# TensorE turns Q and K one behind the other, ahead of two attention runs

## Chip, cores, metric

One core of one Trainium2 chip. The metric is device time in microseconds from the start to the end of one execution; the table gives a median of three.

## The reference, cut to what matters

The input is `x` of 8 sequences x 256 tokens x 128 features. Each half of a block normalises `x`, scales and shifts it by factors made from a second input, applies a sub-network and adds the result, scaled, to `x`. The first sub-network is an attention with 8 heads. The second is a stack of six layers, and most of the time lies there:

```python
for i in range(6):
    x = attn_layer(shift_tokens(x), Wqkv[i], q_scale[i], k_scale[i], Wo[i]) + x
    x = ffn_layer(shift_tokens(x), ln_g[i], ln_b[i], W1[i], b1[i], W2[i], b2[i]) + x
```

`attn_layer` projects to Q, K and V with 16 heads of 64, divides Q and K by their norms, scales and rotates them (rotary tables), lets each window of 32 queries see its own and the previous window, takes a softmax, multiplies with V and projects back to 128. `ffn_layer` is a normalisation, a gated GELU with 341 hidden features and a projection back. All is float32.

## The kernel before

**Slots.** The six layers over 8 sequences make 48 *slots*, `slot(g)` for g from 0 to 47. A sequence has 256 tokens, so a slot has two halves of 128 tokens, m = 0 (even) and m = 1; `n = 2 * pair + m` counts halves. The work is software-pipelined: slot g takes the scores of sequence g, the attention runs and the output projection of sequence g - 1, the mean and variance of the feed-forward of g - 2, its gates, values and down projection of g - 3 (`LAG`), and the projections to Q, K and V of g + 1.

**Engines.** Each engine has its own program, written by hand in its own `slot(g)`, and works through it in order. They meet at semaphores alone: a counter that one instruction raises (`then_inc`) and another engine awaits (`wait_ge`). `CREDIT` is added to counters at the start so that a loop can wait for work of slots that never were. For TensorE a group of matmuls may stand behind several waits; these are instructions of their own in its stream, with sums of the loop variable where it is one.

**Words.** A *turn* (`turn_q`, `turn_k`, `turn_p`, `turn_o`) is 16 transposes (`turn`, L704, tiles of 64x128), which bring Q, K, the probabilities or the attention's output into the layout that the next product wants. An *attention run*, `attend(pair, m, g)` (L945, tiles of 64x32), multiplies the probabilities of half m with V for one half of the heads, g = 0 or 1: 32 matmuls in the code, which the trace records as 64. ScalarE copies each turn's result out of PSUM: `copy_q` (L1274), `copy_k` (L1283), `copy_p` (L1304); `copy_v` (L1289) does it for the projection to V. VectorE takes what attention runs leave (`normalise`: reciprocal L1704, product L1707), and applies the rotary tables (`rope_products`, L1665). SyncE moves V to the layout of the attention runs with DMAs (L374); it waits for the count of `attended`.

**PSUM.** There are eight banks, all in use many times per slot. The Q turn of the even half writes banks 2 and 3, the K turn banks 4 and 5, the first attention run 0 and 1, the second 6 and 7, the turn of the probabilities of the odd half 2 and 3. `project_out(g - 1)` (L970) accumulates in bank 4 over the end of slot g; its last piece is the last work of TensorE in a slot, right behind `down_parted` (L1055 to L1057), which writes bank 1. VectorE reads these two at the end of its slot, in this order: `add` (L1737) from bank 1, raising `f_done`, and `residual` (L1715) from bank 4, raising `att_done`. Then it goes on to the norms (L1679).

**The waits around the change.** The even K turn waits for K to be scaled and for `residual` of the slot before; the even Q turn waits for Q to be scaled and for `copy_v`; the first attention run waits for moved V, copied probabilities, two readings of Q's bank and `add`; the second for `k_read`, two waits, and `f_log`; the odd turn of the probabilities for `centred`, `exped` and `q_copied`:

```python
# turn_k(pair, 0)
pe.wait_ge(s["k_scaled"], CREDIT + n + 1)
pe.wait_ge(s["att_done"], CREDIT + pair - 1)
# attend(pair, 0, 1): k_read(n + 3), then f_log
pe.wait_ge(s["roped"], CREDIT + 4 * n + 4)
pe.wait_ge(s["squared"], CREDIT + 2 * n + 2)
pe.wait_ge(s["f_log"], CREDIT + pair - 1)
# VectorE, end of slot(g): ahead of norms(g + 1, 1)
add(g - LAG)
residual(g - 1)
```

The odd half's turns stand in a row (`turn_q`, `turn_k`, `turn_p`). In five slots ScalarE rounds weights of the next layer shortly ahead of `copy_v` (`after == 6`). `add` starts with slot 3.

Of the kernel before, what the change touches and what calls it, by code (L numbers as in the profile page):

```python
# [71 lines left out]
def build(nc, xT, w1s, w2s, w3T, woT, cT, wmod, wqkv, scales, wo, params, w1, w2, consts, out):  # L72
    with ExitStack() as ctx:
# [568 lines left out]
        def _(pe):  # L642
# [55 lines left out]
            def turn(bank, c, src):  # L698

                width = src.shape[1]
                for t in range(2):
                    r = slice(64 * t, 64 * t + 64)
                    mm = pe.transpose(ps[0:width, bank + t, 64 * c:64 * c + 64], src[r], ident[r, r],  # L704
                                      tile_position=(64 * t, 0))
                return mm
# [84 lines left out]
            def q(pair, m):  # L791

                n = 2 * pair + m
                pe.wait_ge(s["x_split"], CREDIT + 2 * n + 2)
                pe.wait_ge(s["wq_ready"], CREDIT + n + 1)
                if m:
                    pe.wait_ge(s["o_normed"], CREDIT + 2 * n - 6)
                else:
                    pe.wait_ge(s["p_copied"], CREDIT + n - 2)
                project_in(m, 0, 2 * Q_PAIR[m]).then_inc(s["q_proj"], 1)  # L800
# [27 lines left out]
            def q_read(n):  # L828

                pe.wait_ge(s["roped"], CREDIT + 4 * n + 2)  # L830
                pe.wait_ge(s["squared"], CREDIT + 2 * n + 1)
# [5 lines left out]
            def turn_k(pair, m, ff=True):  # L837

                n = 2 * pair + m
                pe.wait_ge(s["k_scaled"], CREDIT + n + 1)  # L840
                if m == 0:
                    pe.wait_ge(s["att_done"], CREDIT + pair - 1)
                elif ff:
                    pe.wait_ge(s["f_prod"], CREDIT + 3 * (pair - LAG) + 3)
                else:
                    q_read(n + 1)
                pe.sem_inc(s["pe_waited"], 1)
                for c in range(H // 2):
                    mm = turn(2 * KT_PAIR[m], c, t_cos[:, m, 1, P * c:P * c + P])
                mm.then_inc(s["k_turned"], 1)  # L850

            def turn_q(pair, m, ff=True):

                n = 2 * pair + m
                pe.wait_ge(s["q_scaled"], CREDIT + n + 1)
                if m == 0:
                    pe.wait_ge(s["v_copied"], CREDIT + n + 1)
                elif ff:
                    pe.wait_ge(s["f_gated"], CREDIT + 3 * (pair - LAG) + 3)
                    pe.wait_ge(s["f_centred"], CREDIT + pair - 1)  # L860
                else:
                    pe.wait_ge(s["o_copied"], CREDIT + n - 2)
                pe.sem_inc(s["pe_waited"], 1)
                for c in range(H // 2):
                    mm = turn(2 * QT_PAIR[m], c, t_cos[:, m, 0, P * c:P * c + P])
                mm.then_inc(s["q_turned"], 1)
# [36 lines left out]
            def turn_p(pair, m, bank=None):  # L903

                n = 2 * pair + m
                pe.wait_ge(s["centred"], CREDIT + 2 * n + 2)
                pe.wait_ge(s["exped"], CREDIT + 2 * n + 2)
                if bank is None:
                    bank = 2 * PT_PAIR[m]
                    if m:  # L910
                        pe.wait_ge(s["q_copied"], CREDIT + n + 2)
                    elif not isinstance(pair, int) or pair < SLOTS - 1:
                        k_read(n + 2)
                pe.sem_inc(s["pe_waited"], 1)
                for h in range(H // 2):
                    mm = turn(bank, h, s_sb[:, h // 4, 2 * (h % 4):2 * (h % 4) + 2, :].rearrange("p c k -> p (c k)"))
                mm.then_inc(s["p_turned"], 1)

            def attend(pair, m, g, bank=None):

                n = 2 * pair + m
                if g == 0:
                    pe.wait_ge(s["v_moved"], CREDIT + 16 * (18 * pair + 8 + 10 * m))
                    pe.wait_ge(s["p_copied"], CREDIT + n + 1)
                if bank is None:
                    bank = 2 * A_PAIR[m][g]
                    if m:
                        if g == 0:
                            pe.wait_ge(s["v_copied"], CREDIT + n + 3)  # L930
                        else:
                            pe.wait_ge(s["o_normed"], CREDIT + 2 * n + 1)
                    elif g == 0:
                        q_read(n + 3)
                        pe.wait_ge(s["f_done"], CREDIT + pair - 2)
                    else:
                        k_read(n + 3)
                        pe.wait_ge(s["f_log"], CREDIT + pair - 1)
                pe.sem_inc(s["pe_waited"], 1)
                for hh in range(4):  # L940
                    for w in range(4):
                        for c in range(2):
                            r = slice(D * c, D * c + D)
                            h = 4 * g + hh
                            mm = pe.matmul(ps[W * w:W * w + W, bank + c, ON * hh:ON * hh + ON],  # L945
                                           p_t[r, h, W * w:W * w + W], v_sb[r, m, w, VD * h:VD * h + ON],
                                           start=True, stop=True, skip_group_check=True,
                                           tile_position=(D * c, W * w))
                mm.then_inc(s["attended"], 1)

            def turn_o(pair, m, bank=None):

                n = 2 * pair + m
                pe.wait_ge(s["o_normed"], CREDIT + 2 * n + 2)
                if bank is None:
                    bank = 2 * OT_PAIR[m]
                    if m:
                        pe.wait_ge(s["p_copied"], CREDIT + n + 2)
                pe.sem_inc(s["pe_waited"], 1)
                for c in range(H // 2):  # L960
                    mm = turn(bank, c, o_n[:, P * c:P * c + P])
                mm.then_inc(s["o_turned"], 1)
# [96 lines left out]

            def slot(g, att=True, norm=True, ff=True, ahead=True):  # L1060
                turn_q(g, 0)
                if att:
                    attend(g - 1, 0, 0)
                turn_k(g, 0)
                if att:
                    attend(g - 1, 0, 1)
                    turn_p(g - 1, 1)
                scores(g, 0, 0)
                scores(g, 0, 1, att=att)
                if att:  # L1070
                    turn_o(g - 1, 0)
                if ahead:
                    q(g + 1, 0)
                if ff:
                    gates_01(g - LAG)
                if ahead:
                    k(g + 1, 0)
                if ff:
                    gate_2(g - LAG)
                v(g, 1)  # L1080
                if ff:
                    values(g - LAG, ahead)
                if norm:
                    pe.wait_ge(s["f_gated"], CREDIT + 3 * (g - LAG) + 3)
                    mean_of_parts("f_x_parted", g - 2, 6, "f_mean")

                if att:
                    attend(g - 1, 1, 0)
                turn_q(g, 1, ff)
                turn_k(g, 1, ff)  # L1090
                turn_p(g, 0)
                if att:
                    attend(g - 1, 1, 1)
                scores(g, 1, 0)
                scores(g, 1, 1)
                if att:
                    turn_o(g - 1, 1)
                if ahead:
                    if not att:
                        pe.wait_ge(s["v_copied"], CREDIT + 2 * g + 2)  # L1100
                    q(g + 1, 1)
                    k(g + 1, 1)
                    if norm:
                        pe.wait_ge(s["centred"], CREDIT + 4 * g + 4)
                        variance(g - 2, 2)
                    if att:
                        project_out(g - 1, end=7)
                    if norm:
                        pe.wait_ge(s["f_log"], CREDIT + g - 1)
                    v(g + 1, 0)  # L1110
                    if ff:
                        q_read(2 * g + 3)
                        down_parted(g - LAG)
                    if att:
                        project_out(g - 1, first=7)
# [13 lines left out]
            g = SLOTS - 1  # L1129
# [782 lines left out]
```

## Time and profile before

| what | value |
|---|---|
| median of 3 runs | 1628.8 us (1627.74 to 1629.36) |
| the profiled execution (its span) | 1632.7 us |
| TensorE busy | 1552.3 us, 95% |
| VectorE busy | 1304.2 us, 80% |
| ScalarE busy | 1293.2 us, 79% |
| GpSimd busy | 1234.2 us, 76% |
| HBM | 12 GB/s over the span |

PE is TensorE's matmuls, PEld its weight loads, DVE VectorE, ACT ScalarE, POOL GpSimd, SPq the DMA queue of SyncE. A busy time counts from an instruction's start to its end. TensorE overlaps its matmuls, so that starts say more than ends there; the end of a matmul is modelled. In a timeline, neighbouring instructions of one line are merged, with their count. "issue" in the chain is time in which an engine waited for nothing that the profile shows. Waits and register work of an engine are not counted as busy.

### The profile page before, as it was taken

What the parts mean: (1) busy time and instruction counts of PE and PEld (TensorE: products, weight loads), DVE (VectorE), ACT (ScalarE), POOL (GpSimd) and SP (SyncE); (2) the same over time, 40 slices, a digit from 0 to 9 for tenths busy, and PEclk for the clock granted to TensorE, in tenths of its full rate; (3) what the DMA queues carried; (4) which work ended last, traced back from release to release, by engine and by line L of the source; (5) the groups of instructions that cost most, each with busy time, mean ns of one, the idle gap of its engine ahead of it and who ended that gap; (6) DMA issues with size and microseconds to landing.
All of it is one profiled execution on the core that took longest, in us unless ns stands there. A gap on an engine that the chain in (4) does not pass through costs nothing.

```text
span 1632.7 us, 90368 instructions
## 1 busy us (share of the span) xinstructions
PE 1552.3 (95%) x37082; PEld 1272.7 (78%) x37082; DVE 1304.2 (80%) x1945; ACT 1293.2 (79%) x2058; POOL 1234.2 (76%) x954
## 2 busy tenths in 40 slices
PE   7898789999999999999999999999999999999986
PEld 3575578888888888888888888888888888888865
DVE  5475768888888888888888888888888888888853
ACT  5596558889788888887888888888888897887863
POOL 2201857888988889889889888889888889888841
PEclk9798799999999999999999999999999999999999
DMA  3000224332334223324233243322342223322221
GB/s 129 1 0 1 50 52 114 75 72 52 77 88 117 67 61 74 93 61 113 69 75 72 75 112 77 75 68 56 93 118 67 67 62 75 93 63 69 69 61 43
DMA packets 75873, 116.75 MB, mean 72 GB/s; under 512 B 17310, under 2 KB 27292, under 8 KB 74908
## 3 DMA queue, kind: packets, MB, share of 16 engines
q1 hardware_dynamic: 75804, 115.99, 28.4%
q8 instruction: 24, 0.39, 0.1%
q14 instruction: 45, 0.37, 0.1%
HBM read 19.04 MB, written 1.05 MB: 12 GB/s over the span
## 4 chain that ended last, share of the span: by engine, by line
PE 94%; issue 3%; DVE 1%; ACT 1%; POOL 0%; DMA 0%; SPq 0%; DVEq 0%; ACTq 0%; POOLq 0%
PE ps L704 17%; PE ps L970 10%; PE ps L945 9%; PE ps L821 9%; PE ps L896 9%; PE ps L824 8%; PE ps L825 8%; PE ps L889 3%; PE ps L992 3%; PE ps L693 2%; PE ps L994 2%; PE ps L993 2%; PE ps L981 1%; PE ps L725 1%; PE ps L1057 1%
## 5 line engine op out<-in xcount | busy, mean ns | idle before, releaser
L467 POOL TENSOR_TENSOR arena<-arena 128x1024 f32<-128x1024 f32 x192 | 457.5, 2383 | 43.6 <-DVE arena L1669 30.1
L476 POOL TENSOR_TENSOR arena<-arena,rnorm 128x1024 f32<-128x1024 f32 x192 | 362.0, 1907 | 83.7 <-ACT rnorm L1267 83.1
L704 PE MATMUL ps<-cst,arena 64*128 64x64 f32 x6656 | 290.2, 230 | 28.9 <-issue 7.5
L704 PEld LDWEIGHTS ps<-cst,arena 64*128 64x128 f32 x6656 | 248.2, 140 | 86.7 <-issue 73.0
L1256 ACT ACTIVATE arena<-ps 128x1024 f32<-128x1024 f32 x192 | 197.1, 1026 | 105.8 <-DVE arena L1669 104.6
L1665 DVE TENSOR_TENSOR arena<-ps,rope 128x1024 f32<-128x1024 f32 x192 | 233.6, 1217 | 22.0 <-PE ps L825 20.9
L1669 DVE TENSOR_TENSOR arena<-ps,rope 128x1024 f32<-128x1024 f32 x192 | 233.1, 1214 | 0.0
L824 PE MATMUL ps<-wqkv_lo,x_hi 128*128 128x512 f32 x576 | 228.8, 397 | 0.0
L825 PE MATMUL ps<-wqkv_hi,x_hi 128*128 128x512 f32 x576 | 228.2, 396 | 0.0
L1679 DVE TENSOR_REDUCE norm<-arena 128x16 f32<-128x1024 f32 x192 | 224.4, 1209 | 0.3 <-ACT arena L1256 0.2
L821 PE MATMUL ps<-wqkv_hi,x_lo 128*128 128x512 f32 x576 | 201.1, 431 | 0.7 <-issue 0.6
L970 PE MATMUL ps<-arena,wo_sb 128*128 128x256 f32 x768 | 182.7, 381 | 2.4 <-ACT arena L1312 2.4
L896 PE MATMUL ps<-k_t,arena 64*32 64x64 f32 x12288 | 167.9, 226 | 4.8 <-issue 4.8
L945 PE MATMUL ps<-v_sb,arena 64*32 64x66 f32 x12288 | 167.1, 227 | 3.5 <-issue 3.2
L970 PEld LDWEIGHTS ps<-arena,wo_sb 128*128 128x128 f32 x768 | 142.9, 191 | 20.7 <-ACT arena L1312 2.8
L896 PEld LDWEIGHTS ps<-k_t,arena 64*32 64x32 f32 x12288 | 135.9, 106 | 29.1 <-issue 6.2
L945 PEld LDWEIGHTS ps<-v_sb,arena 64*32 64x32 f32 x12288 | 136.2, 106 | 21.5 <-issue 4.3
L1695 DVE TENSOR_TENSOR arena<-ps,rmax 128x512 f32<-128x512 f32 x192 | 132.7, 691 | 14.4
L1707 DVE TENSOR_TENSOR arena<-ps,rden 128x512 f32<-128x512 f32 x192 | 132.7, 691 | 14.4
L1691 DVE TENSOR_REDUCE rmax<-ps 128x8 f32<-128x512 f32 x192 | 130.7, 681 | 10.5 <-PE ps L896 10.4
L824 PEld LDWEIGHTS ps<-wqkv_lo,x_hi 128*128 128x128 f32 x576 | 109.2, 190 | 26.6
L825 PEld LDWEIGHTS ps<-wqkv_hi,x_hi 128*128 128x128 f32 x576 | 109.0, 189 | 26.2
(162 smaller groups left out, 2987.9 us busy)
## 6 DMA issues: line engine op xcount, KB each, us to landing
v_sb<-v_nat SPq DMA_DIRECT2D x576, 130.0 KB
v_sb<-v_nat SPq DMA_DIRECT2D x192, 65.0 KB
wqkv_sb<-wqkv SPq DMA_DIRECT2D x6, 1536.0 KB, 6.5
v_sb<-v_sb SPq DMA_DIRECT2D x96, 65.0 KB
wo_sb<-wo SPq DMA_DIRECT2D x6, 512.0 KB, 3.8
w_sb<-w SPq DMA_DIRECT2D x6, 341.0 KB
x<-xT SPq DMA_DIRECT2D x1, 1024.0 KB, 5.3
scl<-scales SPq DMA_DIRECT2D x6, 128.0 KB, 6.2
```

What stands on the lines that cost most here:

```text
L467: pool.tensor_tensor(t_cos[:, m, j, :], t_cos[:, m, j, :], t_sin[:, j, :], ALU.add)\
L476: pool.tensor_tensor(x, x, rnorm[:, H * j:H * j + H].unsqueeze(2).to_broadcast([P, H, D]), ALU.mult).then_inc(s[done], 1)
L704: mm = pe.transpose(ps[0:width, bank + t, 64 * c:64 * c + 64], src[r], ident[r, r], tile_position=(64 * t, 0))
L821: pe.matmul(ps[:, bank + c, :], x_lo[:, m, :], wqkv_hi[:, w], start=True, stop=False)
L824: pe.matmul(ps[:, bank + c, :], x_hi[:, m, :], wqkv_lo[:, w], start=False, stop=False)
L825: mm = pe.matmul(ps[:, bank + c, :], x_hi[:, m, :], wqkv_hi[:, w], start=False, stop=True)
L896: mm = pe.matmul(ps[W * w:W * w + W, bank + c, SPAN * hh:SPAN * hh + SPAN], q_t[r, 4 * g + hh, W * w:W * w + W], k_t[r, 4 * g + hh, P * m ...
L945: mm = pe.matmul(ps[W * w:W * w + W, bank + c, ON * hh:ON * hh + ON], p_t[r, h, W * w:W * w + W], v_sb[r, m, w, VD * h:VD * h + ON], start ...
L970: mm = pe.matmul(ps[:, bank, 0:N], wo_sb[:, c, :], o_t[:, c, :], start=(c == 0), stop=(c == H // 2 - 1), skip_group_check=True)
L1665: dve.tensor_tensor(t_cos[:, m, j, :].rearrange("p (h d) -> p h d", h=H), src.rearrange("p a (h d) -> p (a h) d", h=8), tc.unsqueeze(1).to ...
L1669: dve.tensor_tensor(t_sin[:, j, :].rearrange("p (h s d) -> p h s d", h=H, s=2), src.rearrange("p a (h s d) -> p (a h) s d", h=8, s=2)[:, : ...
L1679: dve.tensor_reduce(norm2[:, H * j:H * j + H, 0], sq[:, j, :].rearrange("p (h d) -> p h d", h=H), AX.X, ALU.add).then_inc(s["normed"], 1)
```

## The change

TensorE's slot began with the Q turn, the first attention run, the K turn, the second attention run and the turn of the probabilities. It now begins with the Q turn, the K turn, both attention runs and the turn of the probabilities. Each group keeps its waits, its banks and its matmuls; nothing changes on the other engines.

```diff
--- before.py
+++ after.py
@@ -1059,10 +1059,9 @@
 
             def slot(g, att=True, norm=True, ff=True, ahead=True):
                 turn_q(g, 0)
+                turn_k(g, 0)
                 if att:
                     attend(g - 1, 0, 0)
-                turn_k(g, 0)
-                if att:
                     attend(g - 1, 0, 1)
                     turn_p(g - 1, 1)
                 scores(g, 0, 0)
```

## Rows read from the trace of the kernel before

**Rows 1.** The page: first line, granted clock by slice, shares of the chain.
```profile
span 1632.7 us, 90368 instructions
...
PEclk9798799999999999999999999999999999999999
...
PE 94%; issue 3%; DVE 1%; ACT 1%; POOL 0%; DMA 0%; SPq 0%; DVEq 0%; ACTq 0%; POOLq 0%
```

**Rows 2.** Timeline of TensorE, head of one slot: start, us, instruction, count.
```profile
1211.39 0.71 PE L704 MATMUL ps<-cst,arena 64*128 64x64 f32 x16
1212.09 0.86 PE L945 MATMUL ps<-v_sb,arena 64*32 64x66 f32 x64
1212.88 0.72 PE L704 MATMUL ps<-cst,arena 64*128 64x64 f32 x16
1213.52 0.86 PE L945 MATMUL ps<-v_sb,arena 64*32 64x66 f32 x64
1214.50 0.71 PE L704 MATMUL ps<-cst,arena 64*128 64x64 f32 x16
1215.14 0.30 PE L889 MATMUL ps<-mask_bf,ident_bf 64*64 64x256 bf16 x4
```

**Rows 3.** Timeline of VectorE, same slot; in brackets the idle time before.
```profile
1211.28 0.48 DVE L1737 SCALAR_TENSOR_TENSOR h<-ps,par,h 128x256 f32 x1 [2.78 <-PE ps L1057]
1211.71 0.42 DVE L1715 TENSOR_TENSOR h<-ps,h 128x256 f32 x1
...
1214.93 0.21 DVE L1704 RECIPROCAL rden<-ps 128x8 f32<-128x8 f32 x1 [0.29 <-issue]
...
1219.71 1.22 DVE L1665 TENSOR_TENSOR arena<-ps,rope 128x1024 f32<-128x1024 f32 x1 [0.18 <-PE ps L825]
```

**Rows 4.** Timeline of TensorE, second half of another slot.
```profile
812.81 0.87 PE L945 MATMUL ps<-v_sb,arena 64*32 64x66 f32 x64
813.75 1.92 PE L704 MATMUL ps<-cst,arena 64*128 64x64 f32 x48
815.60 0.86 PE L945 MATMUL ps<-v_sb,arena 64*32 64x66 f32 x64
```

**Rows 5.** Timeline of all engines, a head behind the rounding of weights.
```profile
857.02 1.02 ACT L1289 ACTIVATE v_nat<-ps 128x1024 f32<-128x1024 f32 x1
...
858.14 0.71 PE L704 MATMUL ps<-cst,arena 64*128 64x64 f32 x16
...
858.28 0.43 DVE L1715 TENSOR_TENSOR h<-ps,h 128x256 f32 x1
...
858.88 0.85 PE L945 MATMUL ps<-v_sb,arena 64*32 64x66 f32 x64
...
861.29 0.71 PE L704 MATMUL ps<-cst,arena 64*128 64x64 f32 x16
```

**Rows 6.** Waits: who waited for whom, us in total, times, longest.
```profile
DVE h L1737 <- PE ps L1057: 122.3, 44, 3.1
```

**Rows 7.** Timeline of all engines, head of the slot with index 3.
```profile
269.75 0.71 PE L704 MATMUL ps<-cst,arena 64*128 64x64 f32 x16
269.85 0.42 DVE L1715 TENSOR_TENSOR h<-ps,h 128x256 f32<-128x256 f32 x1 [3.06 <-PE ps L970]
...
270.40 0.85 PE L945 MATMUL ps<-v_sb,arena 64*32 64x66 f32 x64
...
272.80 0.71 PE L704 MATMUL ps<-cst,arena 64*128 64x64 f32 x16
```

**Rows 8.** The page's costliest groups: busy us, mean ns of one | idle before.
```profile
L945 PE MATMUL ps<-v_sb,arena 64*32 64x66 f32 x12288 | 167.1, 227 | 3.5 <-issue 3.2
```

**Rows 9.** Timeline of ScalarE, the slot of rows 2.
```profile
1212.14 1.03 ACT L1274 ACTIVATE arena<-ps 128x1024 f32<-128x1024 f32 x1
...
1215.25 1.02 ACT L1304 ACTIVATE arena<-ps 128x1024 f32<-128x1024 f32 x1 [0.58 <-PE ps L704]
```

**Rows 10.** Timeline of SyncE's queue, the same slot: its time of issuing.
```profile
1214.42 5.05 SPq L374 DMA_DIRECT2D v_sb<-v_nat  x8
```

## The prediction

> **What bounds the kernel.** I read the page first: a span of 1632.7 us, and the chain that ended last is TensorE for 94% and "issue" for 3%; each other engine has 1% or less of it. The granted clock is at its full level, 2.4 GHz, from the sixth slice on [rows 1]. So there is one question: how far apart does TensorE start its groups of matmuls, before and after? What it loses at one place comes back only if one of its later waits is for something that TensorE itself does not pace.
>
> Then I read the timeline of one slot's head, engine by engine. On TensorE, from start to start [rows 2]: from the Q turn to the first attention run 0.70 us (1211.39 to 1212.09), to the K turn 0.79, to the second run 0.64, to the turn of the probabilities 0.98, together 3.11 us. 0.64 later the scores begin.
>
> The row that matters is on VectorE [rows 3]. `residual` (L1715) starts at 1211.71, behind `add` (L1737), and ends at 1212.13, which is 0.74 us after the start of the Q turn. The K turn of the even half may begin only when this instruction has raised `att_done`: `turn_k(g, 0)` writes banks 4 and 5, and `residual` still reads bank 4. Before the change the K turn starts at 1212.88, 0.75 us later than that. The first attention run covers the wait entirely.
>
> **The change, part by part.** Nothing is added or taken away: 16 transposes move ahead of 64 recorded matmuls, each group with its waits. No DMA issue moves with them. Four distances change or could.
>
> Q turn to K turn. The undisturbed distance I take from the second half of a slot, where three turns stand in a row: the attention run behind them starts 1.85 us after the first, 0.62 a turn [rows 4]. A turn ahead of an attention run takes 0.64 to 0.70, so standing side by side saves turns next to nothing. But now the K turn meets `residual`, which ends at 0.74. From an engine's end to TensorE's start I add 0.10, from the place where a copy visibly holds the Q turn back: the V copy ends at 858.04, the Q turn starts at 858.14 [rows 5]. That gives 0.84 instead of 0.64, a stall of 0.20 us. VectorE can't be earlier: `add` has waited 2.78 us for TensorE's L1057 of the slot before [rows 3], and it does so 44 times, 122.3 us in all [rows 6]. Both instructions keep their place behind TensorE.
>
> K turn to first attention run. Behind a Q turn it was 0.70 here, 0.65 in an early slot, 0.74 where the Q turn itself had waited [rows 2, 5, 7]. I take 0.70.
>
> First to second attention run. The trace has no such pair. The starts of one run's own matmuls lie within 0.64 (0.87 of busy time less 0.23 for the last one [rows 4, 8]): the lower bound. Behind a run the K turn came after 0.79, the turn of Q in the second half after 0.94, the turn of the probabilities after 0.98 [rows 2, 4]. What tells them apart? Not data: the Q copy on which the last one waits had ended at 1213.17, 1.33 us ahead of it [rows 9]. I think it is the waits that the engine must work through: the K turn has two, the other two groups three each. The second attention run has three as well (two in `k_read`, with sums of the loop variable, and `f_log`), and so far they lay behind a turn, where 0.64 shows nothing of them. I take 0.95 and keep 0.64 and 0.98 as ends.
>
> Second run to the turn of the probabilities: the same pair as before, 0.98.
>
> A usual slot then takes 0.84 + 0.70 + 0.95 + 0.98 = 3.47 us against 3.11: 0.36 more.
>
> How many slots? The attention of the slot before runs in 47 of the 48. In 44 of them `add` stands ahead of `residual` [rows 6]. In five of these (ScalarE rounds weights of the next layer ahead of the V copy) the Q turn is late, as at 858.14: `residual` ends at 858.71, so the K turn comes 0.67 after the Q turn, and the head takes 0.67 + 0.70 + 0.95 + 0.98 = 3.30 instead of the 3.15 up to 861.29, 0.15 more [rows 5]. In the first three there is no `add`; `residual` ends at 270.27 in one of them, 0.52 after the Q turn, and holds nothing: 0.64 + 0.70 + 0.95 + 0.97 = 3.26 instead of 3.05, 0.21 more [rows 7]. So 39 x 0.36 + 5 x 0.15 + 3 x 0.21 = 14.0 + 0.8 + 0.6 = 15.4 us. That makes the profiled execution 1648; its span is 3.9 us above the median of the runs shown (1628.8), and from the median I come to 1644.
>
> **Who waits behind it, and whether it comes back.** Behind the waiting K turn stands all of TensorE's queue. VectorE does not feel the later attention: its reciprocal of the first run starts at 1214.93, behind the norms [rows 3], and by the sum the last matmul of that run starts by 1211.39 + 0.84 + 0.70 + 0.64 = 1213.57. ScalarE can copy K earlier, but its next copy waits for the turn of the probabilities in any case (0.58 idle before it [rows 9]); it and what follows up to the gates are 0.36 later too. The scores gain nothing from an earlier K: today they follow the turn of the probabilities at 0.64, the distance of a turn without a wait [rows 2]. SyncE's move of V waits for the second run, starts at 1214.42 and issues for 5.05 us [rows 10]; its reader is the V copy of the slot's second half, behind a projection that is 0.36 later as well. VectorE's rope starts on TensorE's word (0.18 idle for L825 [rows 3]). Every later wait that I find moves along with TensorE; nothing gives the 0.36 back.
>
> **Rivals.** (a) The second attention run follows the first more closely than a turn does. At 0.79, the K turn's distance, a usual slot loses 0.20, the five late ones nothing, the first three 0.05: 8 us, 1637. At 0.64 it is a loss of 0.05 in usual slots and a gain of 0.16 in five and of 0.10 in three: some +1 us, 1630. For it: the two runs have the same tile shape. Against: three waits, and the groups with three that we see behind a run come at 0.94 and 0.98. The turn of the probabilities, 0.34 behind the run's own 0.64 with its copy ready for 1.33 us, speaks against it here.
>
> (b) Faster: the tile shapes. Before, the head changes four times between the 64x128 tiles of turns and the 64x32 tiles of attention; after, twice. The 0.79 to the K turn is 0.15 over the run's own 0.64, which looks like such a price. If `residual` held nothing and both pairs ran on, the head would be 0.64 + 0.65 + 0.64 + 0.98 = 2.91, 0.20 less in 47 slots: 9 us, 1619. It decides only if `att_done` comes 0.20 us sooner than it does, and the second run within 0.84 of the first; the 0.62 of turns in a row and the row of `residual` speak against it. "TensorEngine Tiling (Array Packing)" of the Trainium skill, section "Tiling Modes", says that changing the tiling mode drains the engine; at 0.15 a drain, two saved would be 0.30 a slot, 14 us, 1615 if nothing were lost elsewhere.
>
> (c) The loss is there, but a later wait absorbs it: 1629. Against: the idle times above all end on TensorE's word.
>
> (d) The register work of the first run no longer fits behind a K turn that has itself waited, as at 858.14 or worse, and the second run takes 0.98 or more: 0.5 us a slot in 44, 1651.
>
> **Chances.** Forecast 0.58; (a) 0.22, a quarter of it within 0.2% (3.3 us: less than that a measurement here can't tell from no change); (b) 0.06; (c) 0.06; (d) 0.08. Slower: 0.58 + 0.08 + three quarters of (a), 0.83. Same: 0.05 + 0.06 = 0.11. Faster: 0.06. The range goes from 1634, a distance of 0.73 between the runs (39 x 0.14 = 5.5 us), to 1651, which is (d).
>
> **What would show it.** The K turn starts 0.84 us after the Q turn, some 0.1 after `residual` ends; if it starts at 0.64, the stall is wrong. The second run starts 0.95 after the first; 0.64 or 0.79 is (a). From the Q turn to the turn of the probabilities it is 3.47; VectorE's idle time ahead of rope grows from 0.18 by as much. If the head is longer and the distance between two Q turns is not, it is (c).

## The result and the profile after

Before: median 1629.08 us (1627.74 to 1634.86, four runs). Changed: 1647.73 us (1645.21 to 1651.25, four runs). Ratio 1.0109, 95% interval 1.0086 to 1.0133: slower by 18.65 us, where 15.4 was the sum and 1644 the forecast.

The page of the changed kernel, its span and its chain of waits. Against [rows 1] the chain is still TensorE's; issue and VectorE have each gained a point:

```profile
span 1645.1 us, 90368 instructions
...
PE 91%; issue 4%; DVE 2%; ACT 1%; POOL 0%; DVEq 0%; DMA 0%; SPq 0%; ACTq 0%; POOLq 0%
```

The two spans differ by 12.4 us only, less than the medians, because the profiled execution of before took longer ahead of the loop. The Q turns that open the slots with index 2 and 47 measure the loop alone. The timeline of TensorE, of before:

```profile
240.96 0.71 PE L704 MATMUL ps<-cst,arena 64*128 64x64 f32 x16
...
1563.73 0.71 PE L704 MATMUL ps<-cst,arena 64*128 64x64 f32 x16
```

and of the changed kernel (the window cuts the rows off, their starts count):

```profile
235.88 1.14 PE L704 MATMUL ps<-cst,arena 64*128 64x64 f32 x24
...
1576.39 1.12 PE L704 MATMUL ps<-cst,arena 64*128 64x64 f32 x18
```

Before, 45 slots took 1322.77 us; now 1340.51: 17.74 more, 0.39 a slot. That is nearly all of the loss. The same slot's head as in [rows 2], on TensorE:

```profile
1218.94 0.71 PE L704 MATMUL ps<-cst,arena 64*128 64x64 f32 x16
1219.83 0.71 PE L704 MATMUL ps<-cst,arena 64*128 64x64 f32 x16 [0.18 <-DVE h L1714]
1220.53 1.79 PE L945 MATMUL ps<-v_sb,arena 64*32 64x66 f32 x128
1222.43 0.72 PE L704 MATMUL ps<-cst,arena 64*128 64x64 f32 x16
```

From the Q turn to the turn of the probabilities it is now 3.49 us, 0.38 over the 3.11 of [rows 2]. The two runs are merged into one row; the chain of waits of this stretch parts them (start, us, what, up to the second run; VectorE's lines stand one lower than before, L1714 is `residual`, DVEq its register work):

```profile
1219.05 0.04 DVEq L1714
...
1219.13 0.09 DVEq L1714
...
1219.26 0.43 DVE h L1714
...
1220.54 0.84 PE ps L945 x50
1221.38 0.08 issue
1221.46 0.86 PE ps L945 x50
```

K turn 0.89 after the Q turn, first run 0.71 later, second run 0.92 later, turn of the probabilities 0.97 later. `residual` stands in the chain now. VectorE, same slot, beside [rows 3]:

```profile
1218.83 0.48 DVE L1736 SCALAR_TENSOR_TENSOR h<-ps,par,h 128x256 f32 x1 [2.79 <-PE ps L1057]
1219.26 0.42 DVE L1714 TENSOR_TENSOR h<-ps,h 128x256 f32 x1
...
1227.71 1.23 DVE L1664 TENSOR_TENSOR arena<-ps,rope 128x1024 f32<-128x1024 f32 x1 [0.61 <-PE ps L825]
```

Its idle time ahead of rope rose from 0.18 to 0.61. Over the whole execution (waits: us in total, times, longest) it rose from 20.9 to 37.8 us, 16.9 more, close to the 17.74: VectorE sits out what TensorE loses.

```profile
DVE arena L1664 <- PE ps L825: 37.8, 56, 4.4
...
PE ps L704 <- DVE h L1714: 7.0, 38, 0.2
```

The second row is the stall of the K turn: 38 slots at 0.18 us. And a late slot, as in [rows 5], on TensorE:

```profile
861.11 1.43 PE L704 MATMUL ps<-cst,arena 64*128 64x64 f32 x32
...
864.42 0.40 PE L704 MATMUL ps<-cst,arena 64*128 64x64 f32 x6
```

3.31 us, against 3.15 before.

### The profile page after: what moved, and what is told of

It is laid out like the page before. It is cut to its first block, busy times and chain, and to the rows that moved or that the text cites. A ratio compares the mean times of both kernels' runs of the same rounds, so it can differ in the third digit from the quotient of the medians.

```text
span 1645.1 us, 90368 instructions
## 1 busy us (share of the span) xinstructions
PE 1555.5 (95%) x37082; PEld 1276.2 (78%) x37082; DVE 1304.7 (79%) x1945; ACT 1289.7 (78%) x2058; POOL 1233.9 (75%) x954
## 4 chain that ended last, share of the span: by engine, by line
PE 91%; issue 4%; DVE 2%; ACT 1%; POOL 0%; DVEq 0%; DMA 0%; SPq 0%; ACTq 0%; POOLq 0%
PE ps L704 15%; PE ps L970 10%; PE ps L945 10%; PE ps L896 9%; PE ps L821 9%; PE ps L824 8%; PE ps L825 8%; PE ps L889 3%; PE ps L992 3%; PE ps L994 2%; PE ps L993 2%; PE ps L693 2%; PE ps L981 1%; PE ps L725 1%; PE ps L1055 1%
## 5 line engine op out<-in xcount | busy, mean ns | idle before, releaser
L1255 ACT ACTIVATE arena<-ps 128x1024 f32<-128x1024 f32 x192 | 197.0, 1026 | 104.7 <-DVE arena L1668 102.7
L1664 DVE TENSOR_TENSOR arena<-ps,rope 128x1024 f32<-128x1024 f32 x192 | 233.6, 1216 | 37.8 <-PE ps L825 37.8
L970 PE MATMUL ps<-arena,wo_sb 128*128 128x256 f32 x768 | 182.5, 380 | 2.4 <-ACT arena L1311 2.4
L1303 ACT ACTIVATE arena<-ps 128x1024 f32<-128x1024 f32 x96 | 98.3, 1024 | 81.5 <-PE ps L704 78.4
L970 PEld LDWEIGHTS ps<-arena,wo_sb 128*128 128x128 f32 x768 | 142.7, 191 | 20.5 <-ACT arena L1311 2.8
```

The source lines that it names most:

```text
L970: mm = pe.matmul(ps[:, bank, 0:N], wo_sb[:, c, :], o_t[:, c, :], start=(c == 0), stop=(c == H // 2 - 1), skip_group_check=True)
L1664: dve.tensor_tensor(t_cos[:, m, j, :].rearrange("p (h d) -> p h d", h=H), src.rearrange("p a (h d) -> p (a h) d", h=8), tc.unsqueeze(1).to ...
```

## Experiments

The theory had two costs: the K turn meets `residual`, and the second run's three waits stand behind a run. The rivals were tile shapes, a closer second run, and a later wait that absorbs any of it. Every ratio is to the kernel before, run beside it, with its 95% interval.

**VectorE's order.** The changed kernel with `residual` ahead of `add`:

```diff
-                    if ff:
-                        add(g - LAG)
                     if att:
                         residual(g - 1)
+                    if ff:
+                        add(g - LAG)
                     norms(g + 1, 1)
```

> The changed kernel, with VectorE doing `residual` ahead of `add` at the end of a slot, so that `att_done` comes earlier. Theory: the change costs two separate things, a stall of the K turn on `residual` (about 0.25 us a slot) and 0.28 us of waits that TensorE now works through between the two attention runs. Then the K turn starts 0.64 to 0.68 after the Q turn instead of 0.89, the second run stays 0.93 behind the first, and some 39 x 0.21 = 8 us come back: about 1640 where the changed kernel takes 1648. Rival (the order of the tile shapes or banks is what costs): the K turn comes earlier, but the head is as long as before this edit, 1648.

Measured: 1651.57, ratio 1.0096 (1.0064 to 1.0128), no different from the changed kernel; the expected gain did not come. VectorE's timeline, the same slot:

```profile
1219.28 0.43 DVE L1714 TENSOR_TENSOR h<-ps,h 128x256 f32 x1 [3.17 <-PE ps L970]
```

With nothing ahead of it `residual` starts 0.32 after its slot's Q turn (1218.96), exactly as in the changed kernel. So it is not `add` that holds it. It waits for TensorE's last piece of `project_out` (L970), which starts 0.53 ahead of the Q turn and by its record ends 0.06 behind the turn's start, and then for its own register work.

**The second run's waits.** The changed kernel, the three waits of the second run moved to the end of the slot before:

```diff
+            def second_waits(pair):
+                k_read(2 * pair + 3)
+                pe.wait_ge(s["f_log"], CREDIT + pair - 1)
+                pe.sem_inc(s["pe_waited"], 1)
...
-                    else:
-                        k_read(n + 3)
-                        pe.wait_ge(s["f_log"], CREDIT + pair - 1)
...
                         down_parted(g - LAG)
+                    second_waits(g)
                     if att:
                         project_out(g - 1, first=7)
```

> The changed kernel, with the three waits of the second attention run (`k_read`, `f_log`) moved to the end of the slot before, where they have been met or nearly so. Theory: the second run starts 0.65 after the first instead of 0.93, the K turn still waits at 0.89, and 47 x 0.28 = 13 us come back: about 1635. Rival 1 (two runs side by side are slow in themselves, by banks or by the queue): the distance stays at 0.93, 1648. Rival 2 (the waits were for data that came late): the same time is lost at the end of the slot before, 1648.

Measured: 1635.85, ratio 1.0022 (1.0003 to 1.0042). Most of the loss is gone. TensorE's timeline, a head:

```profile
1237.32 1.49 PE L949 MATMUL ps<-v_sb,arena 64*32 64x66 f32 x128
1238.94 0.71 PE L704 MATMUL ps<-cst,arena 64*128 64x64 f32 x16
```

From the first run to the turn of the probabilities it is 1.62 us instead of 1.90: three waits that had long been met, with the semaphore increment that moves with them, cost 0.28 a slot, because of where they stood. The K turn still waits 0.18 for `residual` there.

**Both edits together.** The diffs of the two above:

```diff
+                    second_waits(g)
...
                     if att:
                         residual(g - 1)
+                    if ff:
+                        add(g - LAG)
```

> The changed kernel with both edits: `residual` ahead of `add`, and the second run's waits at the end of the slot before. Theory: the two costs add up, so 8 + 13 = 21 us come back: about 1627, a head of 0.68 + 0.70 + 0.65 + 0.97 = 3.00 us against 3.10 in the kernel before, which it then beats by 2 to 5 us. Rival (the costs overlap, one hides the other): no better than the better of the two alone, about 1635.

Measured: 1651.55, ratio 1.0100 (1.0074 to 1.0126): what the second edit alone had won (1635.85) is lost again. The first edit brings nothing (above) and moves `add`, and the norms behind it, back by some 0.4 us. TensorE's timeline behind the head:

```profile
1224.80 0.30 PE L889 MATMUL ps<-mask_bf,ident_bf 64*64 64x256 bf16 x4
...
1226.08 0.30 PE L889 MATMUL ps<-mask_bf,ident_bf 64*64 64x256 bf16 x4 [0.15 <-DVE arena L1711]
```

The second scores come 1.28 us after the first (1.09 in the changed kernel), held by VectorE's product of the first attention run, which stands behind the norms. So VectorE's chain from `add` over the norms to that product is as long as TensorE's head.

**The waits' cost in the old order.** The kernel before, the second run's waits put behind the first run, ahead of the K turn; no matmul moves:

```diff
                 if att:
                     attend(g - 1, 0, 0)
+                    second_waits(g - 1)
                 turn_k(g, 0)
```

> The kernel before, in its old order, with the three waits of the second attention run moved from behind the K turn to behind the first run. No matmul and no turn moves. Theory (the waits cost where they stand behind an attention run, and nothing behind a turn): the K turn starts 1.1 to 1.2 us after the first run instead of 0.79, the second run follows it by 0.64 as before, and the kernel is slower by 47 x 0.3 to 0.4 = 14 to 19 us: 1643 to 1648, as slow as the change. Rival (the order of the runs costs, not the waits): no change, 1629.

Measured: 1648.36, ratio 1.0090 (1.0059 to 1.0121). TensorE's timeline:

```profile
1220.02 0.86 PE L949 MATMUL ps<-v_sb,arena 64*32 64x66 f32 x64
1221.19 0.71 PE L704 MATMUL ps<-cst,arena 64*128 64x64 f32 x16 [0.32 <-issue]
```

The K turn comes 1.17 us after the run instead of 0.79 [rows 2]. Three long-met waits (and the increment behind them) are worth 0.38 a slot behind a run, and almost the whole loss of the change, in a kernel that has none of the change's order.

**`residual` in time.** The changed kernel with `project_out`'s last piece ahead of `down_parted`, and `residual` ahead of `add`:

```diff
                     v(g + 1, 0)
+                    if att:
+                        project_out(g - 1, first=7)
                     if ff:
                         q_read(2 * g + 3)
                         down_parted(g - LAG)
-                    if att:
-                        project_out(g - 1, first=7)
...
                     if att:
                         residual(g - 1)
+                    if ff:
+                        add(g - LAG)
```

> The changed kernel; at the end of a slot TensorE does the last piece of `project_out` ahead of `down_parted` instead of behind it, and VectorE does `residual` ahead of `add`. So `residual` no longer waits for TensorE's last work of the slot, which held it in the run with the order of VectorE alone changed (`att_done` stayed at 0.76 us after the Q turn). Theory: `att_done` is there before the Q turn ends, the K turn starts 0.64 to 0.68 after the Q turn instead of 0.89, the head takes 3.28 instead of 3.49 us, and 39 x 0.21 = 8 us come back: about 1640. Rival 1 (the stall only looks like one): the K turn is earlier, the attention run is not, 1648. Rival 2 (as with both edits before): VectorE's `add` is later, and what TensorE wins it loses at the scores, 1648.

Measured: 1635.71, ratio 1.0034 (1.0009 to 1.0059). TensorE's timeline:

```profile
1234.93 1.21 PE L704 MATMUL ps<-cst,arena 64*128 64x64 f32 x32
1236.07 1.80 PE L945 MATMUL ps<-v_sb,arena 64*32 64x66 f32 x128
```

The two turns are one row: 1.14 us up to the run, 0.57 a turn, where the changed kernel took 1.59. So the stall costs 0.45 in such a slot, and not 0.20; VectorE's `residual` now starts at 1234.19, ahead of the Q turn. By the starts of all slots, the heads of slots 2 to 46 are 19.8 us shorter together than in the changed kernel. 4.2 us of it are lost again between `turn_o` and the attention run of the second half, where TensorE's values wait longer for ScalarE's square (the waits of L992's weight loads grow from 15.1 to 19.5 us). The 45 slots are 15.9 us shorter in this trace; the medians differ by 12.

**The old order with its waits away.** The kernel before; the waits of the head that have long been met stand at the end of the slot before (`head_waits` holds those of both runs but for `add`'s, `k_scaled` of the K turn, `centred` and `exped`):

```diff
+            def head_waits(pair):
+                n = 2 * pair
+                pe.wait_ge(s["v_moved"], CREDIT + 16 * (18 * pair + 8))
...
+                pe.wait_ge(s["exped"], CREDIT + 2 * n + 4)
+                pe.sem_inc(s["pe_waited"], 1)
...
                         down_parted(g - LAG)
+                    head_waits(g)
                     if att:
                         project_out(g - 1, first=7)
```

> The kernel before, in its old order, with all waits of the head that are long met (of both attention runs, of K's scaling, of the turn of the probabilities: all but `f_done`, `att_done`, `copy_q`) moved to the end of the slot before. Theory (waits cost behind an attention run): the turn of the probabilities starts 0.80 instead of 0.98 after the second run, the head takes 2.87 to 2.95 instead of 3.10; but VectorE's first product reaches the second scores about 4.7 us after the Q turn, so TensorE then waits there and only 0.05 to 0.10 us a slot stays: 1625 to 1627 where the kernel before takes 1629. Rival (VectorE does not bind): 44 x 0.2 = 9 us, 1620.

Measured: 1627.83, ratio 0.9982 (0.9960 to 1.0004). TensorE's timeline:

```profile
1240.89 0.71 PE L704 MATMUL ps<-cst,arena 64*128 64x64 f32 x16
1241.53 0.86 PE L958 MATMUL ps<-v_sb,arena 64*32 64x66 f32 x64
1242.32 0.71 PE L704 MATMUL ps<-cst,arena 64*128 64x64 f32 x16
...
1243.76 0.71 PE L704 MATMUL ps<-cst,arena 64*128 64x64 f32 x16
1244.39 0.30 PE L890 MATMUL ps<-mask_bf,ident_bf 64*64 64x256 bf16 x4
...
1245.60 0.30 PE L890 MATMUL ps<-mask_bf,ident_bf 64*64 64x256 bf16 x4
```

The head is 2.87 us, 0.24 less than in [rows 2], and the kernel hardly gains: the second scores come 1.21 behind the first, where it was 1.02 before (1215.14 to 1216.16). VectorE's product of the first run ends 0.15 ahead of them:

```profile
1244.76 0.69 DVE L1721 TENSOR_TENSOR arena<-ps,rden 128x512 f32<-128x512 f32 x1
```

So 0.19 of the 0.24 is paid back to VectorE there. The rows also bear on the price of a change of shape. From a turn to a run it is 0.64; from a run to a turn 0.79, where one wait is left.

**Everything in the changed order.** The changed kernel with `head_waits`, the last piece first, `residual` first, and VectorE's first product moved between the two sums of the norms:

```diff
                     dve.tensor_reduce(norm2[:, H * j:H * j + H, 0], sq[:, j, :].rearrange("p (h d) -> p h d", h=H),
                                       AX.X, ALU.add).then_inc(s["normed"], 1)
+                    if j == 0 and between is not None:
+                        normalise(between, 0, 0)
...
-                    normalise(g - 1, 0, 0)
...
-                    norms(g + 1, 1)
+                    norms(g + 1, 1, g)
```

> The changed order with every cost found so far taken away: the last piece of `project_out` first and `residual` ahead of `add`, all long-met waits of the head at the end of the slot before, and VectorE normalising the first run between its two norm sums, so that the second scores do not wait for it. Theory: K turn 0.66 after the Q turn, first run 0.65 later, second run 0.65 later, turn of the probabilities 0.80 later: a head of 2.76 us against 3.10 in the kernel before, 0.3 less in 44 slots as far as VectorE's rope can follow: about 1616 to 1620, faster than both kernels. Rival (side by side the groups do not run closer, or VectorE binds at rope): 1625 to 1629.

Measured: 1638.86, ratio 1.0056 (1.0038 to 1.0073). TensorE's timeline:

```profile
1240.53 1.21 PE L704 MATMUL ps<-cst,arena 64*128 64x64 f32 x32
...
1243.10 0.71 PE L704 MATMUL ps<-cst,arena 64*128 64x64 f32 x16
...
1246.35 0.71 PE L704 MATMUL ps<-cst,arena 64*128 64x64 f32 x16 [0.50 <-DVE arena L1722]
```

The head is down to 2.57 us, and `turn_o` behind the scores waits 0.50 for VectorE's second product. The wait is TensorE's for VectorE in 45 slots, 21.7 us in all. The expectation had no such wait.

**The same in the old order.** The kernel before with `head_waits` and the product between the sums:

```diff
+                    head_waits(g)
...
-                    norms(g + 1, 1)
+                    norms(g + 1, 1, g)
```

> The old order with the long-met waits of the head at the end of the slot before and VectorE normalising the first run between its two norm sums; no other edit. Theory: a head of 2.87 to 2.95 us against 3.10, kept through the scores: 44 x 0.15 to 0.23 = 7 to 10 us, 1619 to 1622. If the new order has a merit of its own (two changes of tile shape less, 0.15 each side), this stays 3 to 5 us above the changed order with all its costs taken away; if it has none, the two are equal.

Measured: 1629.92, ratio 0.9999 (0.9980 to 1.0019); the gain expected did not come here either. The scores wait no longer, and the next one in line does. ScalarE's timeline, and the values on TensorE that wait for its square (L1270):

```profile
1244.79 1.28 ACT L1405 ACT_TABLE_LOAD   x1
...
1246.82 1.02 ACT L1270 ACTIVATE arena<-ps 128x1024 f32<-128x1024 f32 x1
```

```profile
1247.89 0.39 PE L1005 MATMUL ps<-f_hi,w_lo 128*128 128x256 f32 x1 [0.20 <-ACT arena L1270]
```

**ScalarE squares before the first two gates.** Three kernels with this edit: the kernel before; the one just above; and the changed order with `head_waits`, last piece and `residual` first and the norms as before:

```diff
                     act.preload_act_table_set("gelu_and_others")
-                    gate(g - LAG, 0, ps[:, 7, 0:N], 1)
-                    gate(g - LAG, 1, ps[:, 7, N:2 * N], 1)
                 if ahead:
                     square_of(g + 1, 0, 0)
                 if ff:
+                    gate(g - LAG, 0, ps[:, 7, 0:N], 1)
+                    gate(g - LAG, 1, ps[:, 7, N:2 * N], 1)
                     gate(g - LAG, 2, ps[:, 6, 0:N], 2)
                 copy_v(g, 1)
```

> The kernel before, with one edit on ScalarE: after the table load it squares Q of the next slot ahead of the first two gates instead of behind them. TensorE's `values` wait for this square. Theory (why shortening the head gave nothing: the chain from VectorE's centring over ScalarE's exponentials, table load, gates and square reaches `values` as late as TensorE's own): the wait ahead of `values`, about 0.13 us a slot over its floor, goes, so the kernel is faster by 45 x 0.1 = 4 to 6 us. Rival (something else holds the slot at 29.33 us): the same time as the kernel before.

> The old order with the long-met waits early, VectorE normalising the first run between its two norm sums, and now ScalarE's square ahead of the gates too. Without this last edit the head was 0.24 us shorter and the slot as long as before, 29.34 us. Theory: the square ends about 0.35 us earlier, the time won in the head reaches the end of the slot, 29.34 falls to 29.10 to 29.15, and the kernel is faster than the one before by 8 to 10 us. Rival: it stays at 29.3.

> The changed order with the last piece of `project_out` first, `residual` ahead of `add`, the long-met waits early, and ScalarE's square ahead of the gates; VectorE's norms as they were. Theory: the head is 2.6 us, but the second scores wait for VectorE's first product, some 4.7 us after the Q turn, so it is no shorter in effect than the old order with its waits early: a slot of 29.15 to 29.25, faster than the kernel before by 4 to 8 us, and not faster than the old order with the same edits. Rival (the new order has a merit that the runs so far hid): it beats the old order with the same edits.

Measured: 1645.49, ratio 1.0089 (1.0067 to 1.0111); 1632.95, ratio 1.0015 (0.9997 to 1.0034); 1645.29, ratio 1.0107 (1.0079 to 1.0135). All three missed. The first one's ScalarE, and the attention run of the second half on its TensorE:

```profile
1227.85 1.03 ACT L1256 ACTIVATE arena<-ps 128x1024 f32<-128x1024 f32 x1 [0.68 <-DVE arena L1669]
...
1229.84 1.04 ACT L1289 ACTIVATE v_nat<-ps 128x1024 f32<-128x1024 f32 x1
```

```profile
1231.02 0.85 PE L945 MATMUL ps<-v_sb,arena 64*32 64x66 f32 x64 [0.51 <-ACT v_nat L1289]
```

The square waits 0.68 for VectorE's rope; the gates had filled that time. Now gates and the V copy are later, and TensorE waits for the copy: 23.0 us in 45 slots here, 22.4 and 22.3 in 44 in the other two. In the last one the second scores also wait for VectorE's first product, as was expected: 19.4 us in 43 slots.

**The norms out of the way.** The changed order with `head_waits` and the last piece first; VectorE does the norms ahead of `residual` and `add`, in the time in which it waited for TensorE:

```diff
                     rope_products(g + 1, 1, 1)
-                    if ff:
-                        add(g - LAG)
+                    norms(g + 1, 1)
                     if att:
                         residual(g - 1)
-                    norms(g + 1, 1)
+                    if ff:
+                        add(g - LAG)
```

> The changed order with the last piece of `project_out` first and the long-met waits early, and VectorE taking the norms of the next half ahead of `residual` and `add`, in the 2.7 us in which it waited for TensorE at the end of each slot (the gates stand in their old order). Theory: what kept the shorter head from paying was VectorE's chain from `add` over norms, first product and centring to ScalarE's exponentials (centring done 8.15 to 8.2 us after the Q turn in every run, however short the head). With the norms out of it the centring is done about 7.1, the head stays 2.6 us against 3.10, no wait follows at the second scores, and a slot takes 28.8 to 29.0 us against 29.33: 44 x 0.35 to 0.5 = 15 to 22 us faster than the kernel before, 1607 to 1614. Rival (something else holds the slot at 29.3 us, GpSimd or the gates): within 0.3% of the kernel before.

Measured: 1610.23, ratio 0.9866 (0.9842 to 0.9889): faster than both kernels. VectorE's timeline:

```profile
1225.51 0.42 DVE L1728 TENSOR_TENSOR h<-ps,h 128x256 f32 x1
...
1227.81 0.21 DVE L1717 RECIPROCAL rden<-ps 128x8 f32<-128x8 f32 x1 [1.25 <-PE ps L958]
```

and TensorE's:

```profile
1225.77 1.21 PE L704 MATMUL ps<-cst,arena 64*128 64x64 f32 x32
1226.91 1.50 PE L958 MATMUL ps<-v_sb,arena 64*32 64x66 f32 x128
1228.34 0.71 PE L704 MATMUL ps<-cst,arena 64*128 64x64 f32 x16
...
1254.51 1.21 PE L704 MATMUL ps<-cst,arena 64*128 64x64 f32 x32
```

The head is 2.57 us again, the next Q turn comes after 28.74, and VectorE now waits 1.25 us for TensorE where TensorE waited for it. Against the run with everything in the changed order, VectorE's first product stands behind the norms again too, and no run has the one without the other. The norms first in the old order weren't tried, so how much of the 1.3% the order alone gives was not timed. An estimate from the heads: 2.87 less 2.57 is 0.30 in 47 slots, 14 us of the 20 by which the medians differ.

## Why the prediction came out as it did

**The mechanism.** Both costs were named and both are shown. Of the 1.09%, taking away the second run's waits gives back 0.87 and taking away the stall 0.75. The two add up to more than the loss; in the kernel without either, with the norms still behind `residual`, TensorE waits for VectorE instead, 0.50 a slot.

**Q turn to K turn.** 0.84 forecast, 0.89 measured, in 38 slots where 39 were counted: 0.05 in each, 1.9 us of what the sum lacked. Most of the 0.05 is the handover: `residual` ends at 1219.69 and the K turn starts at 1219.83, 0.14 where 0.10 was taken. The reasoning under the number failed twice, without harm to it. The prediction put `residual` "behind `add`"; with `residual` first, it starts no earlier. And "standing side by side saves turns next to nothing" is wrong: without the stall Q and K turn together take 1.14 up to the run, where 0.64 and 0.70 were counted. So the stall costs 0.45 and not 0.20.

**K turn to first run.** 0.70 forecast, 0.70 measured in the slot shown, 0.74 at most in slots 2 to 46.

**First to second run.** 0.95 forecast, 0.92 measured in the slot shown; in seven of the 45 slots it is 1.06 or 1.07, and why was not found. That the waits at this place make the price is shown by the two experiments that moved them. The K turn's 0.79 was read as the price of its two waits; with one wait it stays at 0.79. That fits a price of the shape, but no run has a turn behind a run without any wait.

What in the waits costs, the last slot (index 47) tells in part. It stands behind TensorE's loop, so its waits compare with constants and not with sums of the loop variable; the head has the same waits otherwise. TensorE there, before:

```profile
1565.80 0.86 PE L945 MATMUL ps<-v_sb,arena 64*32 64x66 f32 x64
1566.60 0.27 PE L704 MATMUL ps<-cst,arena 64*128 64x64 f32 x1
```

and changed:

```profile
1577.88 1.63 PE L945 MATMUL ps<-v_sb,arena 64*32 64x66 f32 x128
1579.44 0.27 PE L704 MATMUL ps<-cst,arena 64*128 64x64 f32 x1
```

Before, the turn of the probabilities comes 0.80 after the second run with all its three waits, where it is 0.98 in the loop; the whole head is 2.87 (from 1563.73), as short as with the waits away. Changed, it comes 1.56 after the first run, against 1.90 in the loop and 1.43 where the waits are away. So most of the price seems to lie in the sums of the loop variable, and less in the waits themselves. This is one slot of each kernel; no run kept the waits in place and took the sums away.

**Second run to the turn of the probabilities.** 0.98 forecast, 0.97 measured.

**The count.** It was too small in each kind of slot. A usual head was to grow by 0.36 and grew by 0.38 in the slot shown, but by 0.43 on the mean of the 38 (3.09 to 3.52). The late slot shown came at 3.31 where 3.30 was worked out, but it is the shortest of the five, which grew by 0.23 on the mean and not by 0.15. Of the first three slots, the one with index 3 took 3.41, not 3.26 (its Q turn at 265.03, the turn of the probabilities at 268.44); its two runs are 1.07 apart.

**"Nothing gives the 0.36 back."** It holds in the sum: 0.39 a slot, and VectorE's wait for TensorE grows by nearly as much as TensorE loses. By the starts of slots 2 to 46, their heads grew by 18.1 us together; 1.9 more went between the two scores, and 2.4 came back between `turn_o` and the attention run of the second half. Its converse doesn't hold, and the prediction did not look at it: a shorter head than before is not kept, because VectorE's add, norms and product are as long. The 1.28 us between the scores with both edits, and 1.21 in the old order with its waits away, show it.

**Rivals.** (a), the run close behind, falls: 0.92 and not 0.64 to 0.79. It is true only where the waits aren't there. The Trainium skill, "TensorE: Matmul & The Clock Gate", section "Architectural detail: the array is 16× 32×32, not 1× 128×128", gives TensorE a queue of 64 instructions. The reading of it in (a), that long-met waits are worked through while queued matmuls run, is off by 0.28 to 0.38 us for three waits behind an attention run.

(b): the groups side by side are indeed shorter, with a head of 2.57 against 2.87 where the long-met waits are away: 0.30 for two changes of shape fewer, 0.15 each on the mean. That the shape is the cause is argued, not shown, as the order changes with it. The Trainium skill, "TensorEngine Tiling (Array Packing)", section "Tiling Modes", says that a change of the tiling mode drains the engine; the 0.15 us a change would fit that. It didn't decide: `att_done` and the waits held the head up, the two conditions that the prediction set for it. (c) falls with the Q turns of slots 2 and 47. (d), 0.98 or more between the runs, was counted for 44 slots and came in seven of slots 2 to 46.

**What stays open.** Some 0.9 us of the 18.65 lie outside the stretch between the Q turns of slots 2 and 47 or within the scatter of the runs. In the slot shown the two scores stand 1.09 apart in the changed kernel (1223.07 to 1224.16), and 1.02 in the fastest one (1228.98 to 1230.00); why, was not tried. Nor was the register work of the waits tried by itself.

## To carry to other kernels

Before two groups are put side by side, ask for each wait whether it has long been met, and behind what it stands: here three long-met waits on sums of the loop variable were free among large matmuls and cost 0.28 to 0.38 us behind a run of small ones. With constants in place of the sums, in the last slot, most of that was gone. And when the engine that bounds the kernel gets faster at one place, look up what the next engine in line does there: here TensorE's gain came only once VectorE's norms had been moved into its own idle time.

## What the runs showed of the hardware

- Three long-met waits on sums of the loop variable cost 0.28 us between two attention runs, and 0.38 between a run and a turn. Among the large matmuls at the slot's end they cost nothing that shows: from the first matmul of `down_parted` to the last two of `project_out` it is 1.06 with `head_waits` between them (1239.30 to 1240.36) and 1.08 without (1217.33 to 1218.41).
- With constants, three such waits behind a run left the turn of the probabilities at 0.80, where it is 0.98 with sums of the loop variable and 0.80 with two of the three away (1242.96 to 1243.76); one slot shows it.
- With the long-met waits away it is 0.79 from run to turn (one wait is left there) and 0.64 from turn to run; from run to run 0.64 (1.43 from the first run to the turn in the fastest kernel, less 0.79), and 0.57 a turn where two stand together. Two changes fewer between 64x128 and 64x32 tiles shorten the head by 0.30, an estimate of 0.15 us a change.
- An instruction of VectorE whose operands follow the loop variable starts 0.32 us after the Q turn, and 0.10 in the slot with index 3, where they are constants [rows 7]. From the end of TensorE's last piece it is 0.23 (1219.03 to 1219.26) against 0.04 (269.81 to 269.85), so an estimate of some 0.2 us for the register work behind its wait; the chain shows 0.04 and 0.09 of it as VectorE's own.
